# Splitting the weight copies of an expert stage between VectorE and ScalarE, and moving its marks to GpSimd

## The diff under test

Of the two 128x256 weight blocks of a tile, VectorE copies the first and ScalarE the second, each with a semaphore of its own (`wta`, `wtb` in place of `wt`). Both copy for the tile two ahead of the one whose gelu or sums they do, where it was one ahead; the first two tiles' blocks are copied before the walk's first step. The addition that marks rows to be left out (`goes_to`) goes from VectorE to GpSimd, one tile ahead of its store, as an add in place of a bitwise or.

```diff
@@ -239,7 +239,7 @@
         R = {n: sem("r_" + n) for n in batch_names}
         s_ve = sem("s_ve")
         s_scat = sem("s_scat")
-        names2 = "to wt nx T1 xT L1a L1b hTa hTb L2 ra rb rc ro".split()
+        names2 = "to wta wtb nx T1 xT L1a L1b hTa hTb L2 ra rb rc ro".split()
         Q = {n: sem("q_" + n) for n in names2}
         q_in = [sem(f"q_in{r}") for r in range(RIN)]
         q_out = [sem(f"q_out{r}") for r in range(RO)]
@@ -598,10 +598,11 @@
 
                     offsets[t] = expert_offsets(pe, t)
                     tile_after(pe, "xT", t)
-                    tile_after(pe, "wt", t)
+                    tile_after(pe, "wta", t)
                     if t >= 2:
                         tile_after(pe, "hTa", t - 2)
                     hidden(t, 0, bank[2 + t % 2], "L1a")
+                    tile_after(pe, "wtb", t)
                     if t >= 2:
                         tile_after(pe, "hTb", t - 2)
                     hidden(t, 1, bank[4 + t % 2], "L1b")
@@ -758,7 +759,16 @@
             act.wait_ge(s_desc, 1)
             experts = {}
 
+            def stage_w1(t):
+                if t >= RW:
+                    tile_after(act, "L1b", t - RW)
+                fn(w1_t[:, t % RW, 1, :], w1_sb[:, ds(experts[t][1], HID)], ACT.Copy).then_inc(Q["wtb"], 1)
+
             def step2(t, span):
+                if t == span.start - AHEAD:
+                    for w in range(span.start, min(span.start + 2, span.stop)):
+                        experts[w] = expert_offsets(act, w)
+                        stage_w1(w)
                 if t + 2 in span:
 
                     u = t + 2
@@ -768,8 +778,6 @@
                     fn(xT[:, u % R2, :], bank[u % 2][:, 0:P], ACT.Copy).then_inc(Q["xT"], 1)
                 if t in span:
 
-                    if t == span.start:
-                        experts[t] = expert_offsets(act, t)
                     if t >= R2:
                         tile_after(act, "L2", t - R2)
                     for j, (bank_j, has_hidden, has_gelu) in enumerate(((bank[2 + t % 2], "L1a", "hTa"), (bank[4 + t % 2], "L1b", "hTb"))):
@@ -778,8 +786,9 @@
                             last = fn(hT[:, t % R2, j * KC + c, :], bank_j[:, c * P:(c + 1) * P], ACT.Gelu,
                                       bias=b1_T[:, ds(experts[t][j] + c, 1)])
                         last.then_inc(Q[has_gelu], 1)
-                if t + 1 in span and t in span:
-                    experts[t + 1] = expert_offsets(act, t + 1)
+                if t + 2 in span and t in span:
+                    experts[t + 2] = expert_offsets(act, t + 2)
+                    stage_w1(t + 2)
 
             def walk(span):
                 for t in steps(span):
@@ -882,9 +891,18 @@
                 if 0 <= i - 3 < PAIRS + RES_LAG:
                     powers(i - 3)
 
+            def target(u):
+
+                pool.wait_ge(q_in[u % RIN], arrived(u, RIN))
+                gp.tensor_tensor(goes_to[:, u % RIN, :], rin[:, u % RIN, C_NODE:C_NODE + 1].bitcast(i32),
+                                 unused[:, u:u + 1], ALU.add).then_inc(Q["to"], 1)
+
             def store(span):
+                target(span.start)
                 for u in span:
 
+                    if u + 1 in span:
+                        target(u + 1)
                     tile_after(pool, "to", u)
                     tile_after(pool, "ro", u)
                     gp.indirect_dma_start(
@@ -895,6 +913,7 @@
                     pool.wait_ge(q_out[r], 16 * len(range(r, span.stop, RO)))
 
             pool.wait_ge(s_desc, 1)
+            pool.wait_ge(s_unused, 1)
             tiles(pool, store)
 
 
@@ -1274,10 +1293,8 @@
 
             def stage_w1(t):
                 if t >= RW:
-                    tile_after(dve, "L1b", t - RW)
-                for j, e in enumerate(experts[t]):
-                    last = v.tensor_copy(w1_t[:, t % RW, j, :], w1_sb[:, ds(e, HID)])
-                last.then_inc(Q["wt"], 1)
+                    tile_after(dve, "L1a", t - RW)
+                v.tensor_copy(w1_t[:, t % RW, 0, :], w1_sb[:, ds(experts[t][0], HID)]).then_inc(Q["wta"], 1)
 
             def add_b2(u, j, dst, prior, name):
                 v.scalar_tensor_tensor(dst[:, u % R2, :], b2_bc[:, ds(experts[u][j], D)], rin[:, u % RIN, C_WA + j:C_WA + j + 1],
@@ -1289,6 +1306,10 @@
 
             def step2(t, span):
 
+                if t == span.start - AHEAD:
+                    for w in range(span.start, min(span.start + 2, span.stop)):
+                        experts[w] = expert_offsets(dve, w)
+                        stage_w1(w)
                 if t + 3 in span:
 
                     u = t + 3
@@ -1298,11 +1319,6 @@
                     dve.wait_ge(q_in[u % RIN], arrived(u, RIN))
                     v.tensor_scalar(nx[:, u % R2, :], row[:, 0:D], row[:, C_MEAN:C_MEAN + 1], row[:, C_RSTD:C_RSTD + 1],
                                     ALU.subtract, ALU.mult).then_inc(Q["nx"], 1)
-                    v.tensor_tensor(goes_to[:, u % RIN, :], rin[:, u % RIN, C_NODE:C_NODE + 1].bitcast(i32),
-                                    unused[:, u:u + 1], ALU.bitwise_or).then_inc(Q["to"], 1)
-                if t == span.start:
-                    experts[t] = expert_offsets(dve, t)
-                    stage_w1(t)
                 if t in span:
 
                     add_b2(t, 0, ra, rin[:, t % RIN, 0:D], "ra")
@@ -1314,9 +1330,9 @@
                 if t in span:
                     tile_after(dve, "ra", t)
                     add_b2(t, 1, rb, ra[:, t % R2, :], "rb")
-                if t + 1 in span and t in span:
-                    experts[t + 1] = expert_offsets(dve, t + 1)
-                    stage_w1(t + 1)
+                if t + 2 in span and t in span:
+                    experts[t + 2] = expert_offsets(dve, t + 2)
+                    stage_w1(t + 2)
                 if u in span:
                     if u >= RO:
 
```

## The program it belongs to

```python
def _L0_ffn_ref(x, ...):                # x: 8192 nodes x 128
    probs = softmax(x @ gate_w + gate_b)            # 8 experts
    top2_vals, top2_idx = top_k(probs, 2)
    cw = zeros.at[node, top2_idx].add(top2_vals)
    for w1, b1, w2, b2, we in experts:              # w1 128x256, w2 256x128
        acc += we[:, None] * (gelu(x @ w1 + b1) @ w2 + b2)
    return acc

x = x + gnn(layernorm(x), adj)
x = x + ffn(layernorm(x))
```

## Where the time went without the edit

| stretch of the span, us | PE busy | DVE busy | ACT busy | POOL busy | PE clock granted |
|---|---|---|---|---|---|
| 260 to 275 | 13.40 | 10.99 | 8.20 | 2.25 | 0.73 |
| 300 to 325 | 25.00 | 23.14 | 17.59 | 13.59 | 1.00 |
| 350 to 375 | 24.90 | 22.88 | 17.66 | 13.34 | 1.00 |
| 425 to 443 | 6.24 | 5.46 | 3.56 | 5.84 | 0.79 |

### Profiler output for the unedited kernel

How to read it: one execution, slowest core, us unless ns; L and a number is a source line. 1 busy time by engine, 2 the same in 40 slices (tenths; PEclk the granted TensorE clock), 3 DMA queues, 4 the chain that set the end, 5 groups by cost and what they waited for, 6 DMA issues and landing times. The chain is left out here.

```text
span 443.1 us, 16057 instructions
## 1 busy us (share of the span) xinstructions
PE 395.9 (89%) x4179; PEld 332.8 (75%) x4179; DVE 377.2 (85%) x1892; ACT 307.1 (69%) x1118; POOL 277.6 (63%) x288
## 2 busy tenths in 40 slices
PE   4899999999999999999963249999999999999990
PEld 3577777777777777777642139999999999999980
DVE  2567899999999999999977747999989999998980
ACT  2777898888888888888733126767667676767750
POOL 5544566888888888888877702545555554545551
PEclk9999999999999999999975558999999999999996
DMA  4610923551221210000000122222222212221000
GB/s 122 158 49 28 232 66 118 163 117 53 69 69 51 68 58 27 23 20 29 21 25 34 57 71 61 67 63 60 61 67 69 74 52 72 70 63 47 18 25 5
DMA packets 43709, 28.84 MB, mean 65 GB/s; under 512 B 7720, under 2 KB 41012, under 8 KB 43617
## 3 DMA queue, kind: packets, MB, share of 16 engines
q1 hardware_dynamic: 38656, 19.09, 16.6%
q0 software_dynamic: 4672, 8.67, 5.9%
q10 hardware_dynamic: 288, 0.00, 0.0%
HBM read 17.07 MB, written 11.85 MB: 65 GB/s over the span
## 5 line engine op out<-in xcount | busy, mean ns | idle before, releaser
L890 POOL DMA_INDIRECT out_dram<-ro,goes_to x82 | 88.4, 1078 | 91.0 <-DVE goes_to L1301 86.8
L854 POOL TENSOR_TENSOR pw<-ve,neg_half 128x14 f32<-128x14 f32 (+4 forms) x40 | 88.3, 2208 | 6.2 <-POOL ve L847 3.4
L585 PE MATMUL bank<-w_sb,hT 128*128 x656 | 87.5, 277 | 0.0
L585 PEld LDWEIGHTS bank<-w_sb,hT 128*128 128x128 f32 x656 | 80.7, 194 | 0.1
L778 ACT ACTIVATE hT<-quad,b_T 128x128 f32<-128x128 f32 x164 | 51.6, 365 | 39.7 <-PE quad L578 39.6
L874 POOL DMA_INDIRECT slots<-rows,slot x64 | 64.8, 1013 | 17.3 <-issue 16.7
L578 PE MATMUL quad<-xT,w_t 128*128 128x128 f32 x328 | 56.4, 295 | 2.2 <-DVE w_t L1279 1.3
L1279 DVE COPY w_t<-w_sb 128x256 f32 x164 | 41.3, 293 | 13.3 <-issue 11.7
L778 ACT ACTIVATE hT<-bank,b_T 128x128 f32<-128x128 f32 x164 | 51.4, 373 | 0.4 <-PE bank L578 0.4
L578 PEld LDWEIGHTS quad<-xT,w_t 128*128 128x128 f32 x328 | 43.8, 194 | 10.0 <-issue 2.2
L578 PE MATMUL bank<-xT,w_t 128*128 128x128 f32 x328 | 50.9, 279 | 0.0
(11 more groups left out here) (172 smaller groups left out, 1015.0 us busy)
## 6 DMA issues: line engine op xcount, KB each, us to landing
held<-slots SPq DMA_DIRECT2D x82, 68.0 KB, 1.9
xin<-in_x_dram SPq DMA_DIRECT2D x32, 128.0 KB, 2.7
adjin<-in_adj_dram SPq DMA_DIRECT2D x32, 128.0 KB, 2.3
slots<-filler SPq DMA_DIRECT2D x1, 1904.0 KB, 8.7
out_dram<-ro,goes_to POOLq DMA_INDIRECT x82, 2.4
w_sb<-in_L_ffn_W_dram SPq DMA_DIRECT2D x1, 1024.0 KB
slots<-rows,slot POOLq DMA_INDIRECT x64, 2.4
b_bc<-in_L_ffn_b_dram SPq DMA_DIRECT2D x1, 512.0 KB
```

The costliest lines, as they stand in the source:

```text
L585: last = mm(bank[6 + u % 2][:, j * D:(j + 1) * D], hT[:, u % R2, j * KC + c, :], w2f[:, ds(offsets[u][j] + c * D, D)], start=(c == 0), sto ...
L854: gp.tensor_tensor(pw[:, s % PR, lo:hi], ve[:, s % VR, lo:hi], neg_half[:, lo:hi], ALU.pow).then_inc(S["pw"], 1)
L890: gp.indirect_dma_start(out=out_rows, out_offset=bass.IndirectOffsetOnAxis(ap=goes_to[:, u % RIN, :].bitcast(u32), axis=0), in_=ro[:, u % ...
```

## Forecast, written ahead of the run

VectorE was taken to bound the kernel at 2.02 us a tile; falling to TensorE's 1.89 us saves 9.5 us, plus about 1 us at the start, less what the clock's rise keeps: likeliest 435.8 us, 432.5 to 440.5 (8 in 10).

## Timing with the edit

Run time went down by 2.4%.

The kernel with the change takes 434.81 us (433.95 to 435.66, 4 runs), against 445.54 us before on the same chips: a ratio of 0.976, 95% interval 0.9731 to 0.9789. The profiled execution took 435.66 us, the longest of the four, with a span of 433.8 us.

A forecast was written before the change was run, and what follows sets the result against it.

The forecast's parts named there:

- VectorE sets the pace: Settled expert stage: VectorE, idle only 0.16 us a tile, not TensorE, sets the 2.02 us period.
- The strongest rival: Weights merely came too late for TensorE and VectorE had room; earlier copying alone would give about 434.8 us; no chance given.
- TensorE's floor of 1.89 us: First tiles, with work stored up: TensorE's own period at full clock is 1.89 us, with no gap behind the transpose.
- 0.13 us on 76 tiles, 9.5 us: Expert stage: the period falls from the settled 2.02 to 1.89 us on some 76 tiles, saving 9.5 us.
- VectorE falls to 1.75 us: VectorE loses one copy and the mark, roughly 0.25 us of issue slots; its period falls to about 1.75 us.
- The copy fits on ScalarE: ScalarE takes a 0.384 us copy into 0.48 us idle a tile ahead of the first gelu, with little to spare.
- The outcome that the prediction feared: ScalarE's register load and copies don't overlap: period 2.07 us, kernel about 449 us; slower overall given 0.04.
- GpSimd has room: GpSimd is idle 0.9 us of each tile, ample for the one-column add.
- About 1 us at the start: Stage start: the first hidden product's 1.3 us copy wait falls into VectorE's wait for first rows, saving about 1 us.

## Review

### Why the prediction was right

The main cause of the gain is that VectorE, which set the pace at 2.02 us a tile, gave one of its two weight copies to ScalarE and fell just below the 1.895 us that TensorE needs, with the copies made two tiles ahead so that TensorE waits for neither engine's. In the profiled executions 77 tiles took 1.896 us each in the mean instead of 2.034 us, 10.6 us in all; what lies before and behind these tiles took 1.3 us of it back there (a span of 433.8 instead of 443.1 us). The medians of all runs differ by 10.7 us (445.54 and 434.81 us).

- **VectorE sets the pace: right.** The prediction read this from VectorE having no idle time but 0.16 us of issue a tile. The strongest rival was that the weights only came too late. With both copies left on VectorE but made two tiles ahead, the kernel took 444.82 us, 0.9989 of the kernel before: TensorE no longer waited for the copies but for VectorE's last sum. With only the marks (the one-column addition to `goes_to`) taken from VectorE it took 439.68 us, 5.0 us less than the kernel before.
- **TensorE's floor of 1.89 us, read from the few tiles that ran on stored-up work: right.** It is the period of nearly every tile after the change, and with half of the second product left out (TensorE multiplies by 128 of 256 hidden rows) the period fell to 1.87 us and the time to 432.45 us, 2.4 us less than with the change: TensorE was the limit.
- **0.13 us on 76 tiles, 9.5 us: right in kind, a little small.** The product is 9.9 us, where the prediction wrote 9.5; it measured 10.6 us. The settled period gave 0.12 us a tile; besides, the kernel before had six tiles of 2.2 to 2.4 us among those 77, and at four of them VectorE's copies held it 0.2 to 0.3 us longer than usual. They added to the time while VectorE led, and no transpose of the kernel after comes late for one.
- **VectorE falls to 1.75 us: mis-sized.** With half of TensorE's second product left out, VectorE's own pace showed as 1.87 us. The prediction took about 0.25 us off VectorE's 2.02 for the copy and the mark; 0.15 came off. With the marks back on VectorE in that reduced kernel, the pace was also 1.87 us: the copies' slot, from their start to the next operation's, fell from 0.41 to 0.21 us, but the operation before it held 0.55 us to the copy's start where it was 0.50. So the copy's move alone gave the 0.15 us. The mark's move added nothing to it: it freed 0.07 us, and the copy's slot was 0.06 us longer. With the marks back on VectorE the change took 434.09 us. The error didn't reach the time, because 1.87 is still under 1.895, by a margin of 0.02 us and not of 0.14: that part was luck.
- **The copy fits on ScalarE: right, but only two tiles ahead.** The copy took 431 ns where 384 had been read from a 128x256 copy out of PSUM, and ScalarE kept idle time ahead of the first gelu. The outcome that the prediction feared, 2.07 us a tile with operations that don't overlap, stayed away: each began some 0.12 us before the end of the one ahead, and ScalarE was busy 1.60 us a tile. The Trainium skill, in "ScalarE: Activation LUTs", section "What ACT_TABLE_LOAD costs", gives 186 ns + 0.833 ns per element for an operation with immediate scale and bias, an estimate of 399 ns at 256; the trace has 32 ns more. With both copies one tile ahead the kernel took 441.57 us: ScalarE's copy stood behind the gelus of the tile before, and TensorE waited 0.14 us for it at every second tile. The prediction had not priced the lookahead apart; it is worth 6.8 us with the split copies and nothing without them. Nor is the split worth anything without it: with the marks moved and both copies left on VectorE, one tile ahead, the kernel took 439.68 us.
- **GpSimd has room: right.** When it was behind, GpSimd did a mark and a store in 1.39 us (366.41 to 367.80 us in the trace of the change), well under the tile's 1.90 us.
- **About 1 us at the start: right** in the stage itself (1.2 us). In the profiled execution it is hidden by 2.5 us: the first transpose came 0.8 us later, and the span went on 1.7 us longer behind the tiles, all of it behind the start of the last store. Both vary as much among the other profiled executions (the first transpose from 259.1 to 260.3 us), so they are not put down to the change.

The Trainium skill ("Perfetto Trace Analysis", section "Optimizing Scalar/DVE Operations") says that moving work from a saturated VectorE to ScalarE, or even to GpSimd, may make sense, but that between VectorE and GpSimd it might not help, as the two share an SBUF read port. These runs agree on the first, given the lookahead (10.6 us with the marks left on VectorE). On the second they are mixed: marks moved alone gained 5.0 us, marks moved as well as the copy gained nothing.

### What to carry to other kernels

When one engine waits each round for a late result, test whether the result is late or its maker is full: a maker with no idle time between its operations cannot be helped by asking earlier, only by giving work away. Give away only until the next engine leads; its floor may stand in the trace already, in the first rounds that run on stored-up work. Work that is given to an engine standing further down the chain needs to be asked for a round earlier there, or the wait returns in another place. And what a full engine gains from giving an operation away is not that operation's duration: run the engine as the limit, with the next one's work cut, and read its pace.

### What the runs showed of the hardware that had not been expected

- VectorE's 128x256 copy took 361 ns in the mean (300 to 390 us) with the marks on GpSimd and one copy on ScalarE, but 301 ns with the marks back on VectorE, and 293 ns with the marks on GpSimd and both copies on VectorE. So the marks on GpSimd alone don't lengthen it. What goes with its length is the moment at which it meets a store of GpSimd. In the kernel with the change but both copies only one tile ahead, 23 copies began 0.57 to 0.80 us behind the start of a store and took 0.31 to 0.54 us; every one of them ended 0.11 to 0.12 us behind that store's end, as here:

```profile
353.06 0.99 POOL L907 DMA_INDIRECT out_dram<-ro,goes_to  x1 [0.56 <-POOL goes_to L896]
...
353.66 0.50 DVE L1296 COPY w_t<-w_sb 128x256 f32 x1
```

In the same kernel (300 to 390 us), 17 copies that began 0.43 to 0.50 us behind took 0.29 us, and 13 that began 0.38 to 0.40 us behind took 0.34 to 0.36 us, with the store 1.06 us long instead of 0.99. With the whole change 38 of 47 copies began 0.39 to 0.41 us behind a store's start, took 0.35 to 0.37 us and ended 0.75 to 0.76 us behind it, whenever they had begun; with the marks back on VectorE 40 of 47 began 0.46 to 0.48 us behind and took 0.29 us. So VectorE's copy can be held up by a store on GpSimd, and the mark's move shifted where the two meet. The moment alone doesn't settle who waits: in the kernel before, copies 0.40 us behind a store's start took 0.29 us, and the store 1.10 us. The Trainium skill ("SBUF — State Buffer", section "SBUF: two separate sides") says that GpSimd operations and some VectorE operations (in a two-port mode, or with two inputs in SBUF) lock one pair of ports, and that whichever starts first has it for the whole instruction. The 23 copies that end behind a store agree with a wait; the 17 of 0.29 us that ran within a store, which stayed at 0.99 us, don't agree with a lock for the whole of it. That it is the ports is not shown by any run here.

- The gap of 0.15 to 0.20 us of "issue" ahead of VectorE's copies, whose source offset comes from a register loaded for that tile, didn't shrink when one copy went (0.16 us before the change, 0.19 after). From the start of the operation ahead of the copies to the start of the one behind them VectorE needed 0.91 us with two copies and 0.76 with one (marks on VectorE in both; half of the second product left out in the latter): half the copies saved a sixth. What the rest of that time goes into is not shown.
- What follows the start of the last store to the end of the span varied from 9.8 to 12.1 us between the profiled executions (9.8 us before the change, 11.7 after; 12.1 and 9.8 us in the two runs with half of the second product left out). Part of the spread between runs lies there, and nothing of it is the change's doing that these runs could show.
